# Chunks of 32 rows and four buffers in a 192-to-48 projection between two DRAM tensors

## What was changed

A chunk has 32 rows (4096 pixels) in place of 16, and there are four buffers each of `yin` and `z` in place of two. A partition's run in DRAM is 16 KB per half for a load in place of 8 KB, and 8 KB for a store in place of 4 KB. The loop over the chunks of an image (now four) is unrolled, the four PSUM banks serve the four column groups of one chunk, and a load waits for the chunk four before it.

```diff
-    rows = 16
+    rows = 32
     px = rows * SIDE
     per = SIDE // rows
     half = px // 2
...
-        yin = [sb(f"yin{p}", [HALF, 2, px]) for p in range(2)]
-        z = [sb(f"z{p}", [TOP, half]) for p in range(2)]
+        yin = [sb(f"yin{p}", [HALF, 2, px]) for p in range(4)]
+        z = [sb(f"z{p}", [TOP, half]) for p in range(4)]
...
-                    with sp.Fori(0, per // 2) as i:
-                        for q in range(2):
-
-                            sp.wait_ge(mm1, b * (2 * per) + (i * 4 + 2 * q - 2) + SEED)
-                            sp.dma_start(yin[q][:], yv[:, b, :, bass.ds((i * 2 + q) * px, px)]).then_inc(loaded[q], 16)
+                    for q in range(per):
+                        sp.wait_ge(mm1, b * (4 * per) + (4 * q - 12 + 2 * SEED))
+                        sp.dma_start(yin[q][:], yv[:, b, :, q * px:(q + 1) * px]).then_inc(loaded[q], 16)
...
+                    for q in range(per):
+                        pe.wait_ge(loaded[q], b * 16 + 16)
+                        for c in range(4):
+                            pe.wait_ge(z_done, b * (4 * per) + (4 * q + c - 3 + SEED))
+                            for h in range(2):
+                                for at, lo in ((0, 0), (HI, half)):
+                                    mm = nc.tensor.matmul(ps[c][at:at + C1, :], w1cur[:, h, :], yin[q][:, h, lo + c * 512:lo + (c + 1) * 512],
+                                                          start=(h == 0), stop=(h == 1), skip_group_check=True)
+                            mm.then_inc(mm1, 1)
...
+                        for k in range(4):
+                            act.wait_ge(stored[q][k], b * 16 + 16)
+                        for c in range(4):
+                            act.wait_ge(mm1, b * (4 * per) + (4 * q + c + 1 + 2 * SEED))
+                            nc.scalar.activation(z[q][:, c * 512:(c + 1) * 512], ps[c][:], ACT.Identity, bias=bcur[:, 0:1]).then_inc(z_done, 1)
+                        act.wait_ge(z_done, b * (4 * per) + (4 * q + 4 + SEED))
+                        for k, (at, lo) in enumerate(((0, 0), (HI, half))):
+                            px_at = slice(q * px + lo, q * px + lo + half)
+                            act.dma_start(x1v[C0:C1, b, px_at], z[q][at + C0:at + C1, :]).then_inc(stored[q][2 * k], 16)
+                            act.dma_start(catv[0:C0, b, px_at], z[q][at:at + C0, :]).then_inc(stored[q][2 * k + 1], 16)
```

More of the change, by code:

```diff
@@ L807, in layer1_in @@
         pe_turn = sem("in_pe_turn")
-        loaded = [sem(f"in_loaded{p}") for p in range(2)]
-        stored = [[sem(f"in_stored{p}_{k}") for k in range(4)] for p in range(2)]
+        loaded = [sem(f"in_loaded{p}") for p in range(4)]
+        stored = [[sem(f"in_stored{p}_{k}") for k in range(4)] for p in range(4)]
         mm1 = sem("in_mm1")
@@ L818, in _ @@
             def _(sp):
-                for q in range(2):
+                for q in range(4):
                     for k in range(4):
@@ L828, in _ @@
                 with sp.Fori(0, nb) as b:
-                    with sp.Fori(0, per // 2) as i:
-                        for q in range(2):
-                            sp.wait_ge(mm1, b * (2 * per) + (i * 4 + 2 * q - 2) + SEED)
-                            sp.dma_start(yin[q][:], yv[:, b, :, bass.ds((i * 2 + q) * px, px)]).then_inc(loaded[q], 16)
+                    for q in range(per):
+                        sp.wait_ge(mm1, b * (4 * per) + (4 * q - 12 + 2 * SEED))
+                        sp.dma_start(yin[q][:], yv[:, b, :, q * px:(q + 1) * px]).then_inc(loaded[q], 16)
             @block.tensor
             def _(pe):
-                pe.sem_inc(mm1, SEED)
+                pe.sem_inc(mm1, 2 * SEED)
                 pe.wait_ge(const_in, 80)
@@ L867, in _ @@
                     act.wait_ge(weights_set, b + 3)
[L868 to L880, removed]
+                    for q in range(per):
+                        for k in range(4):
[8 more added lines that the diff above has]
+                            act.dma_start(catv[0:C0, b, px_at], z[q][at:at + C0, :]).then_inc(stored[q][2 * k + 1], 16)
+                for q in range(4):
                     for k in range(4):
-                        act.wait_ge(stored[q][k], nb * 8 * per + 16)
+                        act.wait_ge(stored[q][k], nb * 16 + 16)
             @block.vector
@@ L896, in _ @@
                 with dve.Fori(0, nb) as b:
-                    dve.wait_ge(mm1, b * (2 * per) + SEED)
-                    dve.wait_ge(z_done, b * (2 * per) + SEED)
+                    dve.wait_ge(mm1, b * (4 * per) + 2 * SEED)
+                    dve.wait_ge(z_done, b * (4 * per) + SEED)
                     for h in range(2):
```

## The program it belongs to

```python
x = x + _L0_conv_ref(_gn(x), ...)      # y in the kernel
x = x + _L1_conv_ref(_gn(x), ...)
# in the second layer:
x1 = _c1x1(x, conv1_w)                 # 192 -> 48 channels
x_0, x_05, x_1 = (x1[:, :C0], x1[:, C0:C1 - C0], x1[:, C1 - C0:C1])   # 16 each
x_0o = _c1x1(x_0, conv_0_w, conv_0_b)  # folded into the projection
...                                    # fractional and Fourier transforms of x_05, x_1
return _c1x1(jnp.concatenate([x_0o, ifrft, x_1o], axis=1), conv2_w)
```

## Where the time went without the edit

| what | before |
|---|---|
| median of three runs | 8104.86 us |
| the profiled execution | 8112.85 us, span 8111.2 us |
| TensorE matmuls busy | 6556.8 us (81%) |
| VectorE, ScalarE, GpSimd busy | 34%, 28%, 20% |
| first load of `layer1_in` issued | 5635.1 us |
| first DMA of the next stage issued | 6154.88 us |
| matmuls of `layer1_in` (L859) | 343.5 us busy, x1024 |
| TensorE idle before L859 for a load of `yin` | 154.5 us |

### Its profile

The page is one execution under the profiler, slowest core; times in us unless marked ns, Lnnn a source line. Parts: engine busy times, 40 slices in busy tenths (PEclk is TensorE's granted clock), DMA queues, the critical chain, the costliest instruction groups (busy, mean ns, idle before and its releaser), DMA issues. The chain is left out here.

```text
span 8111.2 us, 211248 instructions
## 1 busy us (share of the span) xinstructions
PE 6556.8 (81%) x86718; PEld 3421.9 (42%) x86718; DVE 2752.5 (34%) x4762; ACT 2281.7 (28%) x4814; POOL 1625.6 (20%) x2950
## 2 busy tenths in 40 slices
PE   0299899988989889998998898997664687888667
PEld 0144444444444444444444444444112454555333
DVE  7522222222222222222222222222003666676534
ACT  0133333332333233333333233332112333333210
POOL 0022212222222222222222222221000013333331
PEclk9999999999999999999999999998776899898778
DMA  8698989988889889898998889998994457777768
GB/s 345 215 223 217 223 197 224 219 201 217 220 207 225 215 203 220 217 225 195 219 222 202 217 212 211 230 228 200 247 247 111 90 140 219 212 221 216 208 198 267
DMA packets 1117502, 1728.22 MB, mean 213 GB/s; under 512 B 208893, under 2 KB 869166, under 8 KB 1090894
## 3 DMA queue, kind: packets, MB, share of 16 engines
q1 hardware_dynamic: 943502, 1210.91, 60.4%
q0 software_dynamic: 160320, 459.05, 20.5%
q10 hardware_dynamic: 12736, 44.06, 1.8%
HBM read 600.61 MB, written 293.86 MB: 110 GB/s over the span
## 5 line engine op out<-in xcount | busy, mean ns | idle before, releaser
L475 PE MATMUL ps_cv<-pa,mats 32*32 32x260 f32 x67584 | 1689.7, 400 | 443.1 <-issue 309.0
L407 POOL DMA_DIRECT2D gp<-gq x2112 | 1138.6, 558 | 4470.4 <-DVE gq L682 3843.9
L499 PE MATMUL ps_out<-gp,wout 128*128 128x256 f32 (+1 forms) x8448 | 1519.3, 385 | 59.6 <-issue 59.0
L682 DVE TENSOR_TENSOR gq<-ps_cv,gq 128x260 f32<-128x260 f32 (+1 forms) x2176 | 754.9, 410 | 2235.5 <-PE ps_cv L475 2228.1
L475 PEld LDWEIGHTS ps_cv<-pa,mats 32*32 32x32 f32 x67584 | 881.7, 105 | 1330.0 <-issue 1111.5
L499 PEld LDWEIGHTS ps_out<-gp,wout 128*128 128x128 f32 (+1 forms) x8448 | 1060.8, 163 | 509.4 <-issue 288.9
L450 PE MATMUL ps_in<-xs,wcur 128*128 128x512 f32 x2048 | 1134.3, 677 | 28.8 <-DVE bcur L724 24.5
L586 ACT ACTIVATE gq<-ps_cv 128x260 f32<-128x260 f32 (+1 forms) x2176 | 645.5, 384 | 1536.0 <-PE ps_cv L475 1532.2
L563 ACT ACTIVATE ha<-ps_in,bcur 128x512 f32<-128x512 f32 x1024 | 650.6, 688 | 1260.9 <-PE ps_in L453 1260.9
L696 DVE TENSOR_TENSOR xr<-ps_out,xr 128x512 f32<-128x512 f32 (+2 forms) x400 | 270.4, 676 | 1688.5 <-PE ps_out L499 1679.3
L450 PEld LDWEIGHTS ps_in<-xs,wcur 128*128 128x128 f32 x2048 | 371.8, 202 | 567.3 <-issue 479.3
(11 more groups left out here) (158 smaller groups left out, 4342.8 us busy)
## 6 DMA issues: line engine op xcount, KB each, us to landing
pa<-ha SPq DMA_DIRECT2D x2048, 130.0 KB
gp<-gq POOLq DMA_DIRECT2D x2048, 130.0 KB
pa<-ha SPq DMA_DIRECT2D x2048, 129.5 KB
st_x<-x SPq DMA_DIRECT2D x32, 3072.0 KB, 9.8
yin<-y_scratch SPq DMA_DIRECT2D x64, 1536.0 KB, 9.2
xs<-x SPq DMA_DIRECT2D x128, 512.0 KB
xr<-x SPq DMA_DIRECT2D x120, 512.0 KB
y_scratch<-xr SPq DMA_DIRECT2D x120, 512.0 KB, 5.5
```

What stands on the lines that cost most here:

```text
L407: pool.dma_start(gp[q][:, 2 * c + n, pos, 0:w], gq[pos:P:4, c, 4 * n:4 * n + 4, 0:w]).then_inc(g_in[c], 16)
L475: mm = nc.tensor.matmul(ps_cv[i][B * j:B * j + B, 0:w], mats[B * i:B * i + B, dr, 8 * k + u, :], pa[B * i:B * i + B, k, u, dr * W:dr * W + w],
L499: mm = nc.tensor.matmul(out[at, lo * n:(lo + 1) * n].rearrange("p (r qy w) -> p r qy w", qy=1 if tail else 2, w=PC), wout[:, a, P:P + Q] i ...
L682: ins = nc.vector.tensor_tensor(g, ps_cv[i][:, 0:w], g, ALU.mult)
```

## Forecast, written ahead of the run

DMA engines set the projection's pace: 384 x 0.89 + 192 x 0.36 = 411 us per engine, at 0.98 some 420, plus 18 at the ends: 438 us, saving 76. Forecast 8029 us, range 7960 to 8085.

## Timing with the edit

Faster: a run takes 0.73% less time than it did.

The changed kernel took 8067.63 us (median of seven runs, 8044.76 to 8104.18) beside 8115.64 us for the kernel before in seven runs. The ratio is 0.9927 with a 95% interval of 0.9909 to 0.9945: about 59 us faster, 45 to 74 by the interval (the two medians alone differ by 48). The profiled execution, the fastest of the seven, took 8044.76 us, span 8043.2 us.

A forecast was written before the change was run, and what follows sets the result against it.

The forecast's parts named there:

- Step 1: In the projection's two stretches, four buffers keep loads queued, also across the image change: DMA share 0.98, from 0.91 to 0.92.
- Step 2: In the projection, 16 KB load packets take 0.89 us (8 KB: 0.49) and 8 KB store packets 0.36 (4 KB: 0.24).
- the case that came true: Projection loads: slow rate belongs to the 96 partitions and channel stride; 0.98 us per packet, stage 480 to 490, saving 25 to 35.
- The line: Projection loads: packet times from 8 KB and the statistics stage's 24 KB give 0.74 us for 16 KB; stage near 385, saving 130.
- Step 3: At the projection's ends, the first load and the last chunk's matmuls and stores are twice as long: plus 18 us.
- Step 4: In the projection, TensorE, busy 161 us of 240, has slack to follow; longer runs of matmuls should hold its clock higher.
- The strongest way to slower: Projection: packets scale straight, four queued loads hold stores back, share stays 0.92, longer ends remain: 8115 us; slower had chance 0.03.

## Afterwards

### Why the direction and rough size were right, and one term was not

**The main cause.** The gain is idle time of the DMA engines that queued loads fill. Before the change a load into one of two buffers waited for the matmuls of the chunk that held the buffer, and the other chunk's traffic was too short to cover that wait: the engines were busy 0.91 of the time and moved 245 GB/s, and between the second load and the third their share fell to 0.23 for 3 us. With the change they are busy all the time and move 273 GB/s, and the stage falls from 519.8 to 477.8 us. With four buffers alone, chunks unchanged, the share is as full and the stage 459.5 us (the kernel at 0.9892 of before, 0.9854 to 0.993). With the larger chunks alone, on two buffers, it is full as well: 479.0 us and 0.9925 (0.99 to 0.9951). So each half does the job by itself, and the two do not add. Both also unroll the loop over the chunks, which no run does alone; before the change the loads' queue spent 445.6 us of the stage waiting for matmuls, which speaks against the loop as the cause.

**Step 1, that idle DMA engines were one of two losses and four buffers end it: right.** The forecast was a share of 0.98; it is 1.01 over the stretches. The median time from a load's issue to its landing rose from 9.2 to 47.8 us, which is time in the queue.

**Step 2, that a packet of twice the length takes less than twice the time: wrong, and the term that was mis-sized.** The forecast took 0.89 us for a 16 KB load packet, between a line through the 8 KB packets of this stage and the 24 KB packets of the statistics stage (0.74 us) and straight scaling (0.98 us). It measured 0.985 us, straight. (The forecast calls the 0.99 us of a 24 KB packet a third of a straight 1.48 us; it is a third less, and the 0.74 us follows from the right reading.) Store packets of 8 KB took 0.453 us, not 0.36. The work per engine is 384 x 0.985 + 192 x 0.453 = 465 us, where 411 was forecast and 469 was there before. So nothing came from the size of the packets, and the stage took 478 us in place of the forecast 438. The forecast had named the case that came true, 0.98 us if the slow rate belongs to the 96 partitions, and weighted it too little. For that case it gave 480 to 490 us; its own terms, with the 18 us at the ends, come to 496, and most of the difference to 478 is the share, 1.01 and not 0.98. Loads with no store beside them say the same: 216 GB/s with 16 KB packets and 226 GB/s with 8 KB, the engines fully busy in both.

The line was false because its two points differ in more than packet size. The statistics stage loads into 128 partitions, and this one into 96. With 128 partitions too the time is straight in the length: the median packet took 0.309 us for 8 KB and 0.611 us for 16 KB (a run of this stage with 128 partitions) and 0.912 us for 24 KB (the statistics stage). With as many bytes at the same DRAM pitch of 64 KB loaded into 128 partitions, the traffic rose from 273 to 427 GB/s and the stage fell to 311.4 us. With 96 partitions kept and the rows contiguous in DRAM it stayed at 266 GB/s, so the pitch is not what holds it down. The run with 128 partitions issued two DMAs per chunk; two DMAs per chunk into 96 partitions gave 292 GB/s, 19 of the 154 GB/s. Shown is that the destination's 96 partitions go with the slow rate; by which mechanism is not. Into them nine in ten of the 16 KB packets took from 0.66 to 1.28 us, up to twice the 0.611.

The Trainium skill, page "SBUF — State Buffer", section "Door 1: The DMA port swizzle", says that the DMA rate depends on how many of 16 ports the partitions reach, that partitions 0 to 63 share eight of them, and that a port carries 27.2 GB/s. An estimate from that page: 96 partitions put two thirds of the bytes on eight ports, at most 326 GB/s, and 128 partitions 435 GB/s. The traces agree in direction (273 to 292 against 427 GB/s), and the figure for 96 partitions is not reached in them. The page "DMA: Bandwidth & Descriptors", section "Latency and other measured facts", says that copies between DRAM tensors run more slowly when their rows lie at a large power-of-two pitch. The pitches that it measures begin at 512 KiB, which no run here has; at the 64 KB here the run with contiguous rows shows no such cost.

**Step 3, the ends: right.** The forecast put 18 us at the ends. The stage less the time of its 125.8 MB at 273 GB/s, 461 us, leaves 17 us (6 by the same sum at 245 GB/s before). The first matmul begins 16.9 us after the first load's issue (9.6 before).

**Step 4, that TensorE would follow: right.** The matmuls of the stage went from 343.5 to 309.2 us busy, and TensorE waited 158.4 us for loads. It also expected longer runs of matmuls to hold the clock higher. The mean over the stretches hardly moved, 0.74 and 0.73 beside 0.71 and 0.72, though the median matmul took 593 ns in place of 876; TensorE is not the limit, so the stage had nothing to gain by it.

**The strongest way to slower,** straight packets with queued loads that hold the stores back at an unchanged share, came about by half: the packets were straight, but the share filled.

**Size.** The forecast was 76 us; the runs show 59 (45 to 74), and the stage accounts for 42 to 47 of it (before took 519.8 and 524.8 us in two traces). The parts of the kernel that the change does not touch took 7565 to 7617 us over eight traces, the changed kernel's being the lowest, so the remainder is within their variation. That 59 lies as near to 76 as it does is therefore in part luck: in the stage itself little more than half of the forecast saving came.

**What stays open:** why 96 partitions load slowly, why two DMAs per chunk take 33 us off the stage (one run), why the DMA engines drift apart at the end when the rows are contiguous (stage 509.7 us), and why, with the engines full, 16 KB packets ran at 273 GB/s and 8 KB packets at 282.

### What to carry to other kernels

Ask first whether the DMA engines are idle in the stage or full: a deeper queue or a longer chunk fills the idle share, and once it is full the other one buys nothing. Take the rate of a transfer only from rows of the same shape: two points that differ in partitions as well as in packet length give no line. Where the engines are full and move 266 to 292 GB/s, as here, while another stage moves 351, look at the partitions the loads land in before making packets longer.

### What was not expected of the hardware

Loads into 96 partitions kept all DMA engines busy at 216 to 226 GB/s with nothing beside them, and 128 partitions let loads and stores together run at 427 GB/s. Packet times were straight in the bytes: into 96 partitions 0.49 us for 8 KB before the change and 0.985 us for 16 KB after it, into 128 partitions 0.309 and 0.611 us. The stores beside the loads took 0.453 us for 8 KB in the first case and 0.317 us in the second, with their own tiles unchanged. Rows that follow each other in DRAM were no faster than rows 64 KB apart: 266 and 273 GB/s.
